# Two chained cross-attention layers: first-layer scores of four batches in plain float32, with the start-up work placed anew

**Profile.** One profiled execution on the slowest core, in us unless ns is written; L12 is line 12 of the kernel. 1 busy time (PEld: TensorE's weight loads), 2 busy tenths in 40 slices (PEclk: granted clock), 3 DMA queues, 4 the chain that ended last, 5 costly groups with the idle time before them and its releaser, 6 DMA issues.

```text
span 81.6 us, 1757 instructions
## 1 busy us (share of the span) xinstructions
PE 72.8 (89%) x453; PEld 52.7 (65%) x453; DVE 63.8 (78%) x184; ACT 54.1 (66%) x158; POOL 43.4 (53%) x83
## 2 busy tenths in 40 slices
PE   4998499799698697999999999999999999999870
PEld 3855395585476565869848875775786749584640
DVE  3647878749999989799995997797688988886630
ACT  0722877709576599699998689369088597957320
POOL 5765217108398798987696265471912880603000
PEclk9999999999999999999999999999999999999999
DMA  1799899998000404000000020002002020202022
GB/s 25 226 249 252 266 281 201 279 232 306 15 0 4 129 4 129 4 0 0 8 0 0 0 64 0 0 4 64 0 8 64 0 68 0 63 1 64 8 64 64
DMA packets 5803, 6.42 MB, mean 79 GB/s; under 512 B 607, under 2 KB 4386, under 8 KB 5794
## 3 DMA queue, kind: packets, MB, share of 16 engines
q1 hardware_dynamic: 5332, 5.56, 25.0%
q0 software_dynamic: 160, 0.52, 2.4%
q10 hardware_dynamic: 302, 0.23, 0.9%
HBM read 5.26 MB, written 1.05 MB: 77 GB/s over the span
## 4 chain that ended last, share of the span: by engine, by line
PE 66%; DVE 16%; ACT 8%; issue 6%; DVEq 0%; ACTq 0%
PE WT L488 9%; PE WT L436 8%; PE bank L454 6%; PE S L422 5%; PE S L337 5%; PE S L423 5%; PE bank L414 4%; PE WT L500 4%; PE bank L512 4%; DVE cT_hl L787 3%; PE S L393 3%; PE bank L371 3%; PE S L394 3%; PE bank L407 2%; DVE cT_h L791 2%
## 5 line engine op out<-in xcount | busy, mean ns | idle before, releaser
L488 PE MATMUL WT<-w,ctxz 128*65 128x256 f32 x64 | 15.3, 381 | 0.0
L266 POOL TENSOR_TENSOR ctxz<-ctx_sb,rz 128x130 f32<-128x130 f32 x16 | 6.5, 404 | 13.0 <-DVE rz L714 13.0
L707 DVE TENSOR_REDUCE nmax<-S 128x2 f32<-128x512 f32 x16 | 10.9, 683 | 1.5 <-PE S L394 1.5
L740 DVE TENSOR_REDUCE nmax<-S 128x1 f32<-128x512 f32 x16 | 10.9, 683 | 1.4 <-PE S L423 1.4
L602 ACT ACTIVATE w<-S,nmax 128x512 f32<-128x512 f32 x16 | 11.0, 689 | 1.6 <-DVE nmax L740 1.2
L257 POOL TENSOR_TENSOR cT_hl<-ctxT_sb,cT_h 64x512 fp32r<-64x512 f32 x8 | 10.7, 1337 | 2.1 <-DVE cT_h L791 2.1
L488 PEld LDWEIGHTS WT<-w,ctxz 128*65 128x65 f32 x64 | 8.5, 137 | 5.2 <-issue 1.2
L393 PE MATMUL S<-g_hh,cT_hl 128*128 128x256 f32 x32 | 10.0, 333 | 0.9 <-ACT g_hh L622 0.3
L295 POOL TENSOR_TENSOR x1b<-x1g,bias_bc 128x256 f32<-128x256 f32 x8 | 5.8, 729 | 8.3 <-DVE o_sb L763 8.0
L582 ACT ACTIVATE w<-S,nmax 128x256 f32<-128x256 f32 x16 | 7.6, 472 | 3.9 <-DVE nmax L707 3.7
L436 PE MATMUL WT<-ident,w 128*128 128x128 f32 x64 | 9.4, 277 | 0.2
(11 more groups left out here) (99 smaller groups left out, 164.5 us busy)
## 6 DMA issues: line engine op xcount, KB each, us to landing
out<-o_sb SPq DMA_DIRECT2D x7, 128.0 KB, 1.8
ctx_sb<-in_ctx SPq DMA_DIRECT2D x4, 130.0 KB, 4.2
ctx_sb<-in_ctx SPq DMA_DIRECT2D x2, 260.0 KB, 8.2
xT_sb<-in_xT SPq DMA_DIRECT2D x4, 128.0 KB, 3.8
x_sb<-in_xr SPq DMA_DIRECT2D x4, 128.0 KB, 4.2
xT_sb<-in_xT SPq DMA_DIRECT2D x2, 256.0 KB, 6.6
ctxT_sb<-in_ctxT SPq DMA_DIRECT2D x2, 256.0 KB, 7.4
x_sb<-in_xr SPq DMA_DIRECT2D x2, 256.0 KB, 8.2
```

The costliest lines, as they stand in the source:

```text
L488: last = t.matmul(RT, ctxz[:, b % 2, c], w0[:, b % 2, c], start=(c == 0), stop=(c == NM - 1))
L707: v.tensor_reduce(nmax0[:, b % 2, 2 * h:2 * h + 2], S0[:, 2 * h:2 * h + 2], AX.X, ALU.max, negate=True).then_inc(nmax0_ready[h], 1)
L740: v.tensor_reduce(nmax1[:, b % 2, n:n + 1], S1[:, n], AX.X, ALU.max, negate=True).then_inc(nmax1_ready[n], 1)
```

**Timings so far.**

| | before |
|---|---|
| time, median of 3 runs | 83.5 us (83.41 to 85.04) |
| profiled execution, its own time | 83.49 us |
| its span | 81.6 us |
| TensorE busy | 72.8 us (89%) |
| VectorE busy | 63.8 us (78%) |
| ScalarE busy | 54.1 us (66%) |
| GpSimd busy | 43.4 us (53%) |

**Task.**

```python
def layer0(x, ctx):
    q, k, v = x @ Wq + bq, ctx @ Wk + bk, ctx @ Wv + bv
    w = softmax(q @ k.T / sqrt(128), axis=rows_of_x)     # normalised over the 256 rows of x
    y = w @ v + x
    return (y - mean(y)) * rsqrt(var(y) + 1e-6) * gamma + beta
def layer1(x, ctx):
    q, k, v = x @ Wq + bq, ctx @ Wk + bk, ctx @ Wv + bv
    w = softmax(q @ k.T / sqrt(128), axis=rows_of_ctx)   # normalised over the 512 context rows
    return x + (w @ v) @ Wo + bo
```

**Modification.** For batches 0 to 3 (`FP = 4`) ScalarE writes G with its bias once, as float32 (`g0_f`), and each score tile is one plain float32 product of the loaded context (with a row of ones added) and `g0_f`. Their rounded contexts are only needed by layer 1. G of batch 1 goes to bank 6 and is computed right after G of batch 0; G of batch 2 comes after the scores of batch 0. Of the casts into `cT_hl`, those of batches 2 to 5 move from VectorE to ScalarE. The weight products come in two parts, in turns 2 and 3, ahead of other work of the turn; the step of VectorE that scales weights stands later in its turn, and ScalarE copies the weights one turn sooner. Of the products on zeros, the 6 become 1 and the 8 go.

```diff
 B_COLS = B_BETA + 1
-WARM = (10, 3, 6, 8)
+WARM = (10, 3, 1)
 EARLY = 6
+FP = 4
...
         xT_sb = sb("xT_sb", [P, B * T])
-        ctxT_sb = sb("ctxT_sb", [L, B * M])
+        ctxT_sb = sb("ctxT_sb", [LA, B * M])
         ctx_sb = sb("ctx_sb", [P, B, NM, LA])
...
+        g0_f = sb("g0_f", [LA, 2, T])
         g0_hh = sb("g0_hh", [2 * L, 2, T], F32R)
...
         G0, G1 = bank7[0:R, 0:T], bank6[0:R, 0:T]
+        G0_1 = bank6[0:R, 0:T]
         RT, R1T = bank4[0:LA, 0:T], bank7[:, 0:T]
...
-        cT_r, cT_r1 = sem("cT_r"), sem("cT_r1")
+        cT_r, cT_ra, cT_r1 = sem("cT_r"), sem("cT_ra"), sem("cT_r1")
         cT_ready = sem("cT_ready")
+        g0_f_ready = sem("g0_f_ready")
         g0_mm, g0_h, g0_l, g0_ready = sem("g0_mm"), sem("g0_h"), sem("g0_l"), sem("g0_ready")
...
                 sp.dma_start(xT_sb[:, lo * T:hi * T], xT[:, lo * T:hi * T]).then_inc(x_in[n], 16)
-                sp.dma_start(ctxT_sb[:, lo * M:hi * M], ctxT[:, lo * M:hi * M]).then_inc(cT_in[n], 16)
+                sp.dma_start(ctxT_sb[0:L, lo * M:hi * M], ctxT[:, lo * M:hi * M]).then_inc(cT_in[n], 16)
...
             pool.memset(cT_h1[L:R, 4:8].bitcast(F32), 1.0).then_inc(bias_rows_late, 1)
-            pool.wait_ge(bias_rows_late, 1)
+            pool.memset(cT_h1[L:R, 0:4].bitcast(F32), 1.0).then_inc(bias_rows_late, 1)
+            pool.wait_ge(bias_rows_late, 2)
             for i in range(-4, B + 5):
...
                 t.matmul(pW1, pb[:, B_WQT1:B_WQT1 + E], pb[:, B_WKT1:B_WKT1 + R], start=True, stop=True).then_inc(prep_mm, 1)
+
+            def prepare_rows():
                 t.matmul(pWvo, pb[:, B_WVT1:B_WVT1 + 2 * L], pb[:, B_WO1:B_WO1 + E], start=True, stop=True)
...
                     pe.wait_ge(prep_act, 1)
-                if b >= 1:
-                    pe.wait_ge(g0_l, b)
-                t.matmul(G0, W0[:, :], xT_sb[:, b * T:(b + 1) * T], start=True, stop=True).then_inc(g0_mm, 1)
+                before = 0 if b == 2 else b - 1
+                if b >= 2 and before < FP:
+                    pe.wait_ge(g0_f_ready, before + 1)
+                elif b >= 2:
+                    pe.wait_ge(g0_l, before + 1 - FP)
+                t.matmul(G0_1 if b == 1 else G0, W0[:, :], xT_sb[:, b * T:(b + 1) * T], start=True, stop=True).then_inc(g0_mm, 1)
                 if b == 0:
...
                     pe.wait_ge(w0_ready[h], b)
-                if b == 1 and h == 0:
-                    keep_busy(WARM[3], S0[:, 0])
-                pe.wait_ge(g0_ready, b + 1)
-                if b == 0:
-                    pe.wait_ge(bias_rows, 2)
-                if b == 4:
-                    pe.wait_ge(bias_rows_late, 1)
+                if b < FP:
+                    pe.wait_ge(g0_f_ready, b + 1)
+                    pe.wait_ge(cT_in[load_of(b)], 16)
+                    if b == 0:
+                        pe.wait_ge(bias_rows, 1)
+                    for c in range(2 * h, 2 * h + 2):
+                        last = t.matmul(S0[:, c], ctxT_sb[:, b * M + c * P:b * M + (c + 1) * P], g0_f[:, b % 2], start=True, stop=True)
+                    last.then_inc(s0_mm[h], 1)
+                    return
+                pe.wait_ge(g0_ready, b + 1 - FP)
+                if b == FP:
+                    pe.wait_ge(bias_rows_late, 2)
                 pe.wait_ge(cT_ready, b + 1)
                 if b < EARLY:
-                    pe.wait_ge(cT_r, b + 1)
+                    pe.wait_ge(cT_ra, b - 1)
                     pe.wait_ge(cT_r1, b + 1)
...
                     pe.wait_ge(prep_act, 4)
+                    pe.wait_ge(bias_rows_late, 2)
+                if b < FP:
+                    pe.wait_ge(cT_ready, b + 1)
+                    if b < 2:
+                        pe.wait_ge(cT_r, b + 1)
+                    else:
+                        pe.wait_ge(cT_ra, b - 1)
+                    pe.wait_ge(cT_r1, b + 1)
                 if b >= 1:
...
                         pe.wait_ge(o_ready, b if b < 6 else 5)
-                    pe.wait_ge(g0_l, min(b + 8, B))
+                    pe.wait_ge(g0_l, B - FP)
                 if b >= 1:
...
                 if b != 5:
-                    pe.wait_ge(g0_l, min(b + 9, B))
+                    pe.wait_ge(g0_l, B - FP)
                     if b >= 1:
...
                 if_batch(mm_s0, i, 0)
-                if_batch(mm_g0, i + 1)
+                if i not in (0, 1):
+                    if_batch(mm_g0, i + 1)
+                if i == -1:
+                    mm_g0(1)
                 if_batch(mm_w1T, i - 6, 0)
...
                 if_batch(mm_s1, i - 5, 0)
+                if i == 2:
+                    prepare_products()
+                if i == 3:
+                    prepare_rows()
                 if_batch(mm_y, i - 2)
                 if_batch(mm_s0, i, 1)
+                if i == 0:
+                    mm_g0(2)
                 if_batch(mm_g1, i - 4)
-                if i == 2:
-                    prepare_products()
                 if_batch(mm_r1T, i - 6)
...
-            act.dma_start(ctxT_sb[:, 0:M], ctxT[:, 0:M]).then_inc(cT_in[0], 16)
+            act.dma_start(ctxT_sb[0:L, 0:M], ctxT[:, 0:M]).then_inc(cT_in[0], 16)
             act.dma_start(wv0_sb[:, :], wv0).then_inc(small_in, 16)
...
                     act.wait_ge(s0_mm[1], b - 1)
+                if b < FP:
+                    a.activation(g0_f[:, b % 2], (G0_1 if b == 1 else G0)[0:LA], ACT.Identity, bias=bg[0:LA, 0:1], scale=1.0).then_inc(g0_f_ready, 1)
+                    return
                 a.activation(g0_hh[0:R, b % 2], G0, ACT.Identity, bias=bg_high[:, 0:1], scale=high_g[:, :]).then_inc(g0_h, 1)
...
+            def round_cT_hl(b):
+                act.wait_ge(cT_in[load_of(b)], 16)
+                a.activation(cT_hl[L:2 * L, b], ctxT_sb[0:L, b * M:(b + 1) * M], ACT.Copy).then_inc(cT_ra, 1)
+
             def repeat_g0(b):
-                act.wait_ge(g0_l, b + 1)
+                act.wait_ge(g0_l, b + 1 - FP)
                 a.activation(g0_hh[L:2 * L, b % 2], g0_hh[0:L, b % 2].bitcast(F32), ACT.Copy).then_inc(g0_ready, 1)
...
                 if_batch(norm, i - 2, 1)
-                if i == 3:
+                if i == 2:
                     copy_weights()
...
                 if_batch(exp1, i - 3, 0)
-                if_batch(repeat_g0, i + 3)
+                if i + 3 >= FP:
+                    if_batch(repeat_g0, i + 3)
                 if_batch(exp0, i + 2, 1)
+                if 2 <= i + 4 < EARLY:
+                    round_cT_hl(i + 4)
             copy_r1T_7(1)
...
             v.memset(high_g[QB_LOW:R, :], 1.0).then_inc(masks_ready, 1)
-            v.memset(cT_h1[L:R, 0:2].bitcast(F32), 1.0).then_inc(bias_rows, 1)
-            v.memset(cT_h1[L:R, 2:4].bitcast(F32), 1.0).then_inc(bias_rows, 1)
+            v.memset(ctxT_sb[L:LA, 0:FP * M], 1.0).then_inc(bias_rows, 1)
...
-                dve.wait_ge(g0_h, b + 1)
+                dve.wait_ge(g0_h, b + 1 - FP)
                 v.scalar_tensor_tensor(out=g0_lq[:, b % 2], in0=G0, scalar=bg[:, 0:1], in1=g0_hh[0:R, b % 2].bitcast(F32),
...
                 dve.wait_ge(cT_in[load_of(b)], 16)
-                v.tensor_copy(cT_h1[0:L, b], ctxT_sb[:, b * M:(b + 1) * M]).then_inc(cT_r1, 1)
+                v.tensor_copy(cT_h1[0:L, b], ctxT_sb[0:L, b * M:(b + 1) * M]).then_inc(cT_r1, 1)
...
                 if_batch(norm, i - 5, 0)
-                if i == 3:
-                    scale_weights()
                 if_batch(invert_z1, i - 7)
...
                 if_batch(write_out, i - 8)
-                if_batch(low_g0, i)
+                if i >= FP:
+                    if_batch(low_g0, i)
+                if i == 3:
+                    scale_weights()
                 if_batch(max1, i - 6, 0)
+                if_batch(max0, i - 1, 1)
                 if_early(round_cT_h1, i + 1)
-                if_batch(max0, i - 1, 1)
-                if_early(round_cT_hl, i + 1)
+                if 0 <= i + 1 < 2:
+                    round_cT_hl(i + 1)
                 if_batch(add_x, i - 3)
```

**Predicted.** It took TensorE to bound the kernel behind 31 us, with the gain made in the batch ring ahead of it. Savings of 1.96 and 1.5 less 1.6 us took about 1.9 us off 83.5: 81.6 us, between 80.3 and 83.8 us.

**Outcome.** New time over old: 0.9656, so faster.

| kernel | time, us | ratio to before, 95% interval |
|---|---|---|
| before | 83.5 | 1 |
| the change | 80.6 (80.57 to 80.61) | 0.9656 [0.9633, 0.9679] |

The changed kernel is 2.9 us faster. The profile shown here is of an execution of 82.28 us (span 80.4 us), in which TensorE's granted clock fell between 9 and 16 us, to 0.50 (the lower of its two levels, 1.2 GHz) from 11.5 to 14 us, and the 1.7 us above 80.6 us lie there; the four other executions, for which the 80.6 us stand, have a span of 78.7 us against 81.6 us before.

The account below looks back on a forecast made before the run.

Parts of the forecast that it names:

- Its main idea: Ahead of 31 us, where TensorE waits on a batch's ring: the gain is the time by which the full stretch starts sooner.
- The 1.05 us for warming products: On the chain before batch 1: eight warming products go, 1.05 us saved.
- the 1.5 us for VectorE: VectorE, nearly full in batches 3 and 4: one cast a batch less and no wait for weight products, counted 1.5 us.
- two terms (0.91 less 1.6 us): Float32 scores: remainder (0.49 us) and repeat (0.42 us) leave batch 0's chain, against 1.6 us of extra TensorE time seen.
- TensorE limits from 31 us on: Behind 31 us TensorE sets the pace, busy 18.52 of 19.00 us; the change acts ahead of that point.
- The cast that it priced at up to 1.29 us: VectorE in batches 3 and 4: loses one cast a batch, up to 1.29 us on the chain.
- 0.91 us off the chain of batch 0: Between G and the scores: rounding remainder (0.49 us) and repeat (0.42 us) drop out, both on batch 0's chain.
- A float32 tile takes 0.45 us: Score products, batches 0 to 3: 0.21 us more a tile than two rounded ones, 3.4 us for sixteen, 1.6 us seen.
- The rival forecast: From batch 1 on TensorE limits, all 3.4 us seen, clock falls: 86.4 us; slower by over 2% given 0.14.
- the 1.5 us named: In the rival: with fewer warming products the granted clock falls for some microseconds, about 1.5 us of slow products.

**Why the prediction was right, and where its terms were off.**

The prediction said 81.6 us in a range of 80.3 to 83.8 us; 80.6 us were measured, 1.0 us below the point and inside the range, and the direction is right. The gain of 2.9 us is one and a half times the 1.9 us foretold. Its main idea held, that the gain is made ahead of 31 us; the terms that it was added up from held only in part. The 1.05 us for warming products was put too high, the 1.5 us for VectorE too low, and the float32 scores alone, whose two terms (0.91 less 1.6 us) make a loss of 0.7 us, gave 0.4 us. That these errors partly offset each other is luck.

**The main cause of the gain is the new place of the weight products and of the steps that use them: VectorE takes the maximum of batch 2 ahead of the scaling of the weights, and ScalarE's copies of the weights are done before layer 1 needs them.** With that part alone the kernel before took 81.53 us, a ratio of 0.9768 or 1.9 us of 83.5 us, and the maximum started at 15.61 us and not at 17.79 us. With that part alone undone the changed kernel took 81.9 us, 1.3 us more than 80.6 us, and VectorE stood idle for 2.61 us at the scaling. The trace before shows it already: the scores were done at 14.85 us, VectorE was idle for 1.71 us with the product of the weights as releaser, and the maximum stood behind it. The three moves inside this part (products, scaling, ScalarE's copies) were not tried one by one, but the trace with this part alone tells them apart in size: of the 2.18 us by which the maximum came sooner, 1.30 us were left at the product for layer 1's G, and 0.48 us more came at layer 1's first score product, for which TensorE had stood idle until ScalarE's last copy.

Point by point:

- *TensorE limits from 31 us on, and the gain is made ahead of it.* Right. From 31 to 50 us it is busy 18.52 us before and 19.00 us after, and layer 1's first score product came sooner by nearly what the end did, with the placement of the weight products alone 1.78 us against 2.0 us of the span.
- *1.5 us for VectorE's relief and the wait for the weight products.* This is the term that was mis-sized. The placement alone gave 1.9 us (1.3 us when it was undone in the changed kernel), and the casts of the context moved to ScalarE another 0.44 us, as the changed kernel with the casts put back took 81.04 us. The prediction named the wait last and behind the cast, though VectorE's 1.71 us of idle time was the larger thing, and it had nothing for the 0.48 us that TensorE waited for ScalarE's copies. The cast that it priced at up to 1.29 us takes 0.42 us by itself; the rest of that row was a wait beside GpSimd's work, as told below.
- *0.91 us off the chain of batch 0, as the remainder and the repeat fall out.* This step failed. With the float32 scores and the early G alone on the kernel before, the scores of batch 0 started 0.85 us sooner, but their maximum at 7.88 us against 7.93 us, since VectorE's casts stand ahead of it and two of them stretched from 0.41 us to 1.3 us beside GpSimd's work. Only 0.22 us were left when TensorE came to the work of batch 1, at 9.68 us for 9.90 us.
- *1.05 us for eight warming products (products on zeros ahead of batch 1's scores).* With the six and the eight put back the scores of batch 1 started 1.06 us later and the end came 0.7 us later. The mechanism held; about two thirds of the size reached the end, since the scores that follow them take 1.73 us, and 2.04 us where they start on an idle engine.
- *A float32 tile takes 0.45 us, 0.21 us more than two rounded products; 3.4 us in all, 1.6 us seen.* The tile's price held (0.43 us). With all of the price and all of the savings together the float32 scores alone moved the time by 0.4 us, to 83.1 us, and the changed kernel with rounded scores took 81.22 us (80.66 to 81.77), which can't be told from 80.6 us for sure. How much of the 3.4 us is seen was not isolated from what it saved.
- *The rival forecast, 86.4 us by a full TensorE chain and a lower clock.* TensorE did become the limit from the scores of batch 1 on, from 9.68 to 23.8 us, but at a start that the other parts had moved forward. A fall of the granted clock to a mean of 0.65 between 12 and 16 us did occur in one execution of five and cost 1.7 us, near the 1.5 us named. The fewer warming products are not shown to bring it: the kernel before, with all of them, has executions of 84.7 to 85.8 us too, at a mean granted clock of 0.953 to 0.979.

Adding up, placement 1.3 to 1.9 us, warming products 0.7 us, casts 0.44 us and float32 scores 0.1 to 0.6 us hold the 2.9 us. The parts are not independent, which the placement's own two values show. The early G of batches 1 and 2 was in no run by itself.

**What to carry to other kernels.**

In a pipeline of engines that each work in order, look for an engine's idle time whose releaser is a one-time product, and ask which recurring step stands queued behind it: 0.47 us of set-up work for VectorE, put one step too early, kept it idle for 1.71 us, more than three times its own length. Taking steps out ahead of a result pays only if the engine that uses the result is free to take it sooner, so check what else stands in that engine's queue ahead of it: here the scores came 0.85 us sooner and their maximum 0.05 us. And a tuned filler, like products on zeros placed before a wait ends, should be priced anew when the chain around it changes; here 1.05 us of them had come to cost 0.7 us.

**What the hardware showed that was not expected.**

VectorE's cast of 64x512 from float32 to float32r in SBUF takes 0.41 us, and when it is issued while a long GpSimd instruction runs it ends 0.28 to 0.29 us after that one ends: with the float32 scores alone the GpSimd memset ran from 3.46 to 5.26 us, the cast from 4.23 to 5.54 us; the GpSimd subtraction ran from 5.68 to 7.11 us, the cast from 6.08 to 7.40 us. Before, the cast at 4.23 us had no GpSimd work beside it and took 0.41 us. It is GpSimd's second memset, new in the change, that meets the first cast. The kernel before has the same thing further on: its cast of 1.29 us from 24.22 us ended at 25.51 us, 0.28 us after a GpSimd subtraction that ran from 23.97 to 25.23 us. The maximum from PSUM that ran from 7.88 us, beside GpSimd's next subtraction, kept its 0.69 us. The Trainium skill, page "SBUF — State Buffer", section "SBUF: two separate sides", says that VectorE's two-port modes and GpSimd share a pair of ports under an exclusive lock, and that whoever comes second is blocked until the other is done; the trace agrees, with ends 0.28 and 0.29 us behind GpSimd's. That is less than the 0.41 us of a cast, so part of a cast's time must lie ahead of the wait. What the kernel would gain by moving those casts was not tried.

In one execution of the changed kernel with rounded scores, score products took 0.21 us where 0.12 us is usual, until 16.1 us, and the profile's granted clock reads 1.00 all the while; that execution took 81.66 us, three others of the same kernel 80.66, 80.78 and 81.77 us. A product over 256 columns is as slow at the very start of the kernel before too: its ten products on zeros take 0.23 us each and the next three 0.22 us, also at a reading of 1.00, but its score products are at 0.12 us from 7.54 us on. So what differs is how long the slow stretch lasts. That execution's TensorE timeline has an idle time of 0.27 us early on, for the load of the first weights:

```profile
1.05 2.31 PE L341 MATMUL S<-warm 128*128 128x256 bf16 x10 [1.05 <-DVE warm L713]
3.63 0.74 PE L348 MATMUL S<-pa 128*128 128x97 f32 x2 [0.27 <-DMA pa<-in_packA]
```

In the profile of the kernel before there is no idle time ahead of that product, which starts at 3.16 us. Whether the idle time brought the slow products was not tried, and the cause stays open.
